# First edge stage of a graph network: scalars stacked with their scaled copy for one message product, edge attributes loaded earlier in the queue's step

## What was changed

The turned scalars of the source rows are written twice, into partitions 0 to 63 and 64 to 127 of one tile (`hT_s`): ScalarE first copies the gathered scalars twice side by side (`twin`), and the transpose of 64 columns becomes one of 128. VectorE scales the upper half in place by the distance, and the two 64-row products (`Wm_ss` with the scaled scalars, `Lm_s` with the plain ones) become one 128-row product with the two weights stacked. The distance is broadcast to 128 partitions, not 96. In SyncE's step the attribute loads for the next group go ahead of the last spreads and the clears.

```diff
-        raw_s = ctx.enter_context(nc.sbuf_tensor("w_raw_s", [S0, 160], F32))
+        raw_s = ctx.enter_context(nc.sbuf_tensor("w_raw_s", [2 * S0, 160], F32))
...
-        load(raw_s[:, 0:64], W["Wm_ss"])
-        load(raw_s[:, 64:128], W["Lm_s"])
-        load(raw_s[:, 128:160], W["Wm_sv"])
+        load(raw_s[S0:2 * S0, 0:64], W["Wm_ss"])
+        load(raw_s[0:S0, 64:128], W["Lm_s"])
+        load(raw_s[0:S0, 128:160], W["Wm_sv"])
...
-        vec = sb("e0_vec", [P, TPG, 2, VD])
+        vec, twin = sb("e0_vec", [P, TPG, 2, VD]), sb("e0_twin", [P, TPG, 2, S0])
...
-        hT_s, hT_v = sb("e0_hT_s", [S0, GE]), sb("e0_hT_v", [VD, GE])
...
-        dist, dirs = sb("e0_dist", [VD, GE]), sb("e0_dirs", [VD, GE])
+        hT_s, hT_v = sb("e0_hT_s", [2 * S0, GE]), sb("e0_hT_v", [VD, GE])
+        far_v, dir_v, turn_v = sb("e0_far_v", [VD, GE]), sb("e0_dir_v", [VD, GE]), sb("e0_turn_v", [VD, GE])
+        dist, dirs = sb("e0_dist", [2 * S0, GE]), sb("e0_dirs", [VD, GE])
...
-                    sp.dma_start(dist[:, :], DR["ea_t"][3, at].partition_broadcast(VD)).then_inc(attr_loaded, 16)
+                    sp.dma_start(dist[:, :], DR["ea_t"][3, at].partition_broadcast(2 * S0)).then_inc(attr_loaded, 16)
...
                 def step(o, c, n, n2):
+                    if n:
+                        attributes(*n)
                     if c:
                         spread_x_v(*c, 1)
                         spread_a_v(*c, 3)
                         clear(*c)
-                    if n:
-                        attributes(*n)
...
-                    nc.vector.tensor_tensor(far_s[:, :], hT_s[:, :], dist[0:S0, :], ALU.mult)
-                    nc.vector.tensor_tensor(far_v[:, :], hT_v[:, :], dist[:, :], ALU.mult)
+                    far_s = hT_s[S0:2 * S0, :]
+                    nc.vector.tensor_tensor(far_s, far_s, dist[S0:2 * S0, :], ALU.mult)
+                    nc.vector.tensor_tensor(far_v[:, :], hT_v[:, :], dist[0:VD, :], ALU.mult)
...
+                    nc.scalar.copy(twin[:, :, :, :], bcast(rows[b][:, :, 1, 0:S0], 2, 2))
...
-                    nc.scalar.copy(out, x[0:(VD if k % 2 else S0), 0:GE]).then_inc(ring_freed, 1)
+                    nc.scalar.copy(out, x[0:(S0, VD, 2 * S0, VD)[k], 0:GE]).then_inc(ring_freed, 1)
...
+                        elif k:
+                            ins = nc.tensor.transpose(x[0:2 * S0, j * P:(j + 1) * P],
+                                                      twin[:, j, :, :].rearrange("p k u -> p (k u)"), eye)
...
-                    nc.tensor.matmul(x[S0:2 * S0, 0:GE], ws[:, 0:S0], far_s[:, :], start=True, stop=False)
-                    nc.tensor.matmul(x[S0:2 * S0, 0:GE], ws[:, S0:2 * S0], hT_s[:, :], start=False, stop=False)
+                    nc.tensor.matmul(x[S0:2 * S0, 0:GE], ws[:, 0:S0], hT_s[:, :], start=True, stop=False)
```

More of the change, by code:

```diff
@@ L200, in stage_weights @@
         by8, by4 = "p (v j) -> p j v", "p (b v j) -> p b j v"
-        moves = [(ws[:, 0:S0].rearrange("p (j v) -> p j v", j=8), raw_s[:, 0:S0].rearrange(by8, j=8), 1 / 8),
-                 (ws[:, S0:2 * S0].rearrange("p (j v) -> p j v", j=8), raw_s[:, S0:2 * S0].rearrange(by8, j=8), 1 / 8),
+        moves = [(ws[S0:2 * S0, 0:S0].rearrange("p (j v) -> p j v", j=8), raw_s[S0:2 * S0, 0:S0].rearrange(by8, j=8), 1 / 8),
+                 (ws[0:S0, 0:S0].rearrange("p (j v) -> p j v", j=8), raw_s[0:S0, S0:2 * S0].rearrange(by8, j=8), 1 / 8),
                  (wv[:, 0:S0].rearrange("p (j v) -> p j v", j=8), raw_v[:, 0:S0].rearrange(by8, j=8), r32 / math.sqrt(3)),
@@ L206, in stage_weights @@
         for i in range(3):
-            moves.append((ws[:, 2 * S0 + 32 * i:2 * S0 + 32 * i + 32].rearrange("p (j v) -> p j v", j=4),
-                          raw_s[:, 2 * S0:2 * S0 + V0].rearrange(by8, j=4), 1 / 8))
+            moves.append((ws[0:S0, S0 + 32 * i:S0 + 32 * i + 32].rearrange("p (j v) -> p j v", j=4),
+                          raw_s[0:S0, 2 * S0:2 * S0 + V0].rearrange(by8, j=4), 1 / 8))
         for k in range(8):
@@ L616, in stage_edges0 @@
         rows = [sb(f"e0_rows{b}", [P, TPG, 2, D]) for b in range(2)]
-        vec = sb("e0_vec", [P, TPG, 2, VD])
+        vec, twin = sb("e0_vec", [P, TPG, 2, VD]), sb("e0_twin", [P, TPG, 2, S0])
         sT = [sb(f"e0_sT{b}", [2 * S0, GE]) for b in range(2)]
         xT_v, aT_v = sb("e0_xT_v", [VD, GE]), sb("e0_aT_v", [VD, GE])
-        hT_s, hT_v = sb("e0_hT_s", [S0, GE]), sb("e0_hT_v", [VD, GE])
-        far_s, far_v, dir_v, turn_v = (sb("e0_far_s", [S0, GE]), sb("e0_far_v", [VD, GE]), sb("e0_dir_v", [VD, GE]),
-                                       sb("e0_turn_v", [VD, GE]))
-        dist, dirs = sb("e0_dist", [VD, GE]), sb("e0_dirs", [VD, GE])
+        hT_s, hT_v = sb("e0_hT_s", [2 * S0, GE]), sb("e0_hT_v", [VD, GE])
+        far_v, dir_v, turn_v = sb("e0_far_v", [VD, GE]), sb("e0_dir_v", [VD, GE]), sb("e0_turn_v", [VD, GE])
+        dist, dirs = sb("e0_dist", [2 * S0, GE]), sb("e0_dirs", [VD, GE])
         x_s, a_s = sb("e0_x_s", [128, 4, GE]), sb("e0_a_s", [128, 8, GE])
@@ L1031, in turn @@
                             ins = nc.tensor.transpose(x[0:VD, j * P:(j + 1) * P], vec[:, j, k // 2, :], eye)
+                        elif k:
+                            ins = nc.tensor.transpose(x[0:2 * S0, j * P:(j + 1) * P],
+                                                      twin[:, j, :, :].rearrange("p k u -> p (k u)"), eye)
                         else:
-                            ins = nc.tensor.transpose(x[0:S0, j * P:(j + 1) * P], rows[b][:, j, k // 2, 0:S0], eye)
+                            ins = nc.tensor.transpose(x[0:S0, j * P:(j + 1) * P], rows[b][:, j, 0, 0:S0], eye)
                     ins.then_inc(ring_made, 1)
@@ L1040, in message @@
                     ws, wv = T["w_msg_s"], T["w_msg_v"]
-                    nc.tensor.matmul(x[S0:2 * S0, 0:GE], ws[:, 0:S0], far_s[:, :], start=True, stop=False)
-                    nc.tensor.matmul(x[S0:2 * S0, 0:GE], ws[:, S0:2 * S0], hT_s[:, :], start=False, stop=False)
+                    nc.tensor.matmul(x[S0:2 * S0, 0:GE], ws[:, 0:S0], hT_s[:, :], start=True, stop=False)
                     nc.tensor.matmul(x[S0:2 * S0, 0:GE], wv[:, 0:S0], dir_v[:, :], start=False, stop=True).then_inc(ring_made, 1)
                     pe.wait_ge(ring_freed, ring_at(c, "msg", 0))
-                    nc.tensor.matmul(ps_ring[vector_bank(c, b, 0)][0:VD, 0:GE], ws[:, 2 * S0:2 * S0 + VD], hT_s[:, :], start=True,
+                    nc.tensor.matmul(ps_ring[vector_bank(c, b, 0)][0:VD, 0:GE], ws[0:S0, S0:S0 + VD], hT_s[0:S0, :], start=True,
                                      stop=True).then_inc(p1_made, 1)
@@ L1777, in gnn_kernel @@
         "ident": [128, 128], "halves": [128, S0], "earlier": [P, P], "spare": [P, 1], "eps": [NP, 1], "a_all": [NP, node_chunks(N) * RPC],
-        "ea": [P, NT, 4], "w_pair": [128, 40, 64], "w_vec": [128, 8, 128], "w_msg_s": [S0, 2 * S0 + VD],
+        "ea": [P, NT, 4], "w_pair": [128, 40, 64], "w_vec": [128, 8, 128], "w_msg_s": [128, S0 + VD],
         "w_msg_v": [VD, S0 + 2 * VD], "eye_out": [VD, VD],
```

## What the kernel has to compute

```python
xj = node_features[col]
s = xj[:, :64]
v = xj[:, 64:].reshape(e, 32, 3)
m0 = s @ Wm_ss * dist * INV8 + jnp.einsum('eui,ei->eu', v, r_vec) @ Wm_vv * (INV_SQRT3 * INV_SQRT32)
m1 = (s @ Wm_sv)[:, :, None] * r_vec[:, None, :] * INV8 + jnp.einsum('eui,uw->ewi', v, Wm_vs) * dist[:, :, None] * INV_SQRT32
m0 = m0 + s @ Lm_s * INV8
m1 = m1 + jnp.einsum('eui,uw->ewi', v, Lm_v) * INV_SQRT32
msg = jnp.concatenate([m0, m1.reshape(e, 96)], axis=-1)
agg = jax.ops.segment_sum(msg, row, num_segments=n)
a0, a1 = agg[:, :64], agg[:, 64:].reshape(n, 32, 3)
u0 = jnp.einsum('nu,nv,uvw->nw', xs, a0, Wu_ss) * INV64 + jnp.einsum('nui,nvi,uvw->nw', xv, a1, Wu_vv) * (INV_SQRT3 * INV32)
u1 = jnp.einsum('nu,nvi,uvw->nwi', xs, a1, Wu_sv) * INV_SQRT2048 + jnp.einsum('nui,nv,uvw->nwi', xv, a0, Wu_vs) * INV_SQRT2048
```

## Baseline

| what | value |
|---|---|
| time, median of 3 runs | 5384.02 us (5356.97 to 5414.71) |
| the profiled execution's own time | 5364.0 us |
| its span | 5362.2 us |
| TensorE matmul busy | 4673.9 us, 87% of the span |
| VectorE busy | 3819.5 us, 71% |
| GpSimd busy | 3682.8 us, 69% |
| ScalarE busy | 1496.6 us, 28% |
| between 2000 and 3000 us: TensorE, VectorE, GpSimd, ScalarE busy | 937.24, 789.98, 765.87, 102.86 us |
| the same stretch: mean granted clock of TensorE, DMA share | 0.96, 0.70 |

### One profiled run, no edit

The page is one execution under the profiler, slowest core; times in us unless marked ns, Lnnn a source line. Parts: engine busy times, 40 slices in busy tenths (PEclk is TensorE's granted clock), DMA queues, the critical chain, the costliest instruction groups (busy, mean ns, idle before and its releaser), DMA issues. The chain is left out here.

```text
span 5362.2 us, 76910 instructions
## 1 busy us (share of the span) xinstructions
PE 4673.9 (87%) x23337; PEld 2128.6 (40%) x23337; DVE 3819.5 (71%) x6065; ACT 1496.6 (28%) x3216; POOL 3682.8 (69%) x2051
## 2 busy tenths in 40 slices
PE   4886899999999999999999999999957777786999
PEld 3664222222222222222222222222236767674665
DVE  4885787777777777887777877787834444444887
ACT  4553011111111111111111111111046666654775
POOL 1223777777777777777777777777647777774666
PEclk9777899999999999999999999999977777787999
DMA  6886766676766677666676667766624333436886
GB/s 193 291 292 197 179 172 172 171 171 169 169 172 169 171 170 173 171 169 172 171 171 172 172 169 173 170 170 166 147 51 62 60 63 61 63 47 221 308 309 227
DMA packets 620052, 897.80 MB, mean 167 GB/s; under 512 B 211382, under 2 KB 563297, under 8 KB 619966
## 3 DMA queue, kind: packets, MB, share of 16 engines
q1 hardware_dynamic: 402063, 809.96, 53.4%
q0 software_dynamic: 214400, 85.00, 11.1%
q10 hardware_dynamic: 3503, 1.79, 0.2%
HBM read 653.65 MB, written 241.31 MB: 167 GB/s over the span
## 5 line engine op out<-in xcount | busy, mean ns | idle before, releaser
L819 POOL TENSOR_TENSOR e_duoP<-e_x_v,e_a_v 128x1000 f32<-128x1000 f32 x400 | 1070.7, 2992 | 36.7 <-PE e_ps_u L1017 36.3
L1017 PE MATMUL e_ps_u<-e_duoD,t_w_pair 128*64 128x500 f32 x3200 | 823.5, 616 | 175.8 <-DVE e_duoD L883 172.0
L875 DVE TENSOR_TENSOR e_duoD<-e_x_s,e_a_s 128x1000 f32<-128x1000 f32 x600 | 704.2, 1215 | 163.2 <-PE e_ps_u L1017 155.1
L811 POOL TENSOR_TENSOR e_duoP<-e_x_s,e_a_s 128x1000 f32<-128x1000 f32 x200 | 469.9, 2350 | 426.0 <-PE e_ps_u L1017 383.1
L908 DVE TENSOR_TENSOR e_prod<-e_ps_y,e_a_v 128x1500 f32<-128x1500 f32 x400 | 683.4, 1709 | 94.3 <-PE e_ps_r L1072 90.9
L908 DVE TENSOR_TENSOR e_prod<-e_ps_y,e_x_v 128x1500 f32<-128x1500 f32 x400 | 681.6, 1704 | 0.0
L1017 PE MATMUL e_ps_u<-e_duoP,t_w_pair 128*64 128x500 f32 x2400 | 628.9, 617 | 16.6 <-POOL e_duoP L811 16.1
L834 POOL DMA_INDIRECT x<-e_total,e_put x200 | 462.4, 2312 | 240.2 <-DMA x<-e_total,e_put 113.0
L1061 PE MATMUL e_ps_y<-e_sT,t_w_vec 64*128 64x500 f32 x1600 | 459.2, 663 | 3.5 <-DVE e_prod L908 3.4
L1072 PE MATMUL e_ps_r<-e_prod,t_sum_x 128*32 128x500 f32 x2400 | 445.4, 634 | 9.3 <-DVE e_prod L908 9.3
L1072 PE MATMUL e_ps_r<-e_prod,t_sum_a 128*32 128x500 f32 x2400 | 415.5, 595 | 28.8 <-DVE e_prod L908 28.8
(11 more groups left out here) (200 smaller groups left out, 8117.3 us busy)
## 6 DMA issues: line engine op xcount, KB each, us to landing
e_a_v<-a_v SPq DMA_DIRECT2D x600, 250.0 KB
e_a_s<-a_s SPq DMA_DIRECT2D x400, 250.0 KB
e_x_v<-x_v SPq DMA_DIRECT2D x300, 250.0 KB
e_x_s<-x_s SPq DMA_DIRECT2D x200, 250.0 KB
n_pre<-agg SPq DMA_DIRECT2D x49, 768.0 KB, 6.6
n_odd<-agg_odd SPq DMA_DIRECT2D x49, 768.0 KB, 7.6
agg<-e_zero SPq DMA_DIRECT2D x200, 187.5 KB
agg_odd<-e_zero SPq DMA_DIRECT2D x200, 187.5 KB
```

The costliest lines, as they stand in the source:

```text
L811: nc.gpsimd.tensor_tensor(out[:, :, :], bcast(x_s[:, k, :], 1, 2), a_s[:, 2 * m:2 * m + 2, :], ALU.mult).then_inc(made_p, 1)
L819: nc.gpsimd.tensor_tensor(out[:, :, :], bcast(x_v[:, i, k, :], 1, 2), a_v[:, i, 2 * m:2 * m + 2, :], ALU.mult).then_inc(made_p, 1)
L875: nc.vector.tensor_tensor(out[:, :, :], bcast(x_s[:, k, :], 1, 2), a_s[:, 2 * m:2 * m + 2, :], ALU.mult).then_inc(made_d, 1)
L1017: ins = nc.tensor.matmul(ps_u[half, 0:GE], T["w_pair"][:, first + n, :], x[:, n, :], start=(q == 0), stop=(q == len(BOTH) - 1))
```

## Timing with the edit

About level: a run takes 0.48% less time than it did.

The changed kernel takes 5343.95 us (median of 9 runs, 5340.31 to 5348.74) against 5380.64 us for the kernel before in the same comparison (9 runs). The ratio, as estimated from the runs of both, is 0.9952, 95% interval 0.9933 to 0.9971: half a per cent faster, where about 5 per cent was forecast. (The two medians alone lie 36.69 us apart, 0.7%.) The profiled execution's span is 5342.7 us.

A forecast was written before the change was run, and what follows sets the result against it. TensorE and VectorE together were taken to bound the first edge stage's 66.4 us period; gains of 5.6 and 4.7 to 6.6 us were taken as 5.9 us, over 49 periods 289 us: 5384 to about 5095 us, range 5020 to 5200.

The forecast's parts named there:

- all of the 4.68 us: VectorE, first edge stage: the wait from 2049.45 to 2054.13 belongs to the attributes alone; VectorE gains 4.7 to 6.6 us.
- the step that was read: First edge stage, the period of about 66.4 us where VectorE stood 7.69 us on the attributes, until 2054.13.
- 3.60 us of idle time: TensorE, once per period of the first edge stage: idle until VectorE releases it; all 3.60 us given back.
- 0.93 us of slow matmuls: TensorE: four matmuls behind the idle take 1.94 us, elsewhere 1.01 us; at least 0.93 us given back.
- The message product that went, 1.05 us: TensorE, first edge stage: one message product of two goes, giving back 1.05 us a period.
- The forecast of 5.9 us a period: First edge stage: the gain taken for each period of about 66.4 us, 289 us over 49 periods.
- both engines had to shrink: First edge stage: TensorE's and VectorE's times must both shrink for the period to shrink.
- its own terms on TensorE gave 5.6 us: TensorE, per period: 3.60 us idle, at least 0.93 us slow matmuls and 1.05 us message product, together 5.6 us.
- The rival that was feared: Earlier attributes push the last six vector spreads back some 1.8 us; each period grows, near 5470 us; slower given 0.03.

## Review

### Why the prediction was wrong

**The outcome and its main cause.** The change made the kernel 0.5% faster (5343.95 us, ratio 0.9952), where about 5095 us were forecast. The gain is the stacking's: with the stacking alone, the ratio was 0.9933 (0.9908 to 0.9958). The earlier attribute loads, from which most of the gain was to come, gave nothing: alone their ratio was 1.001 (0.998 to 1.0039). VectorE's first scaling product used to wait for the attributes until near the end of GpSimd's pair of vector products, and in 36 of 46 groups was then held until that pair had ended. With the attributes there in time, it is held until the end of that pair all the same: idle plus busy time at this product is 8.45 us a group before and 8.40 us after.

**The step that failed.** The prediction held that all of the 4.68 us between ScalarE's last copy and the start of the first scaling product belonged to the attributes, so that VectorE would gain 4.68 us and more. It looked at the last wait and not at what stood right behind it: a hold by GpSimd was no term of its sum, and it measured 5.16 - 0.68 = 4.48 us a group in the changed kernel. The product has two operands in SBUF, and GpSimd's two products ran from 2048.93 to 2054.24 us in the step that was read; the product ended 0.56 us after them before the change, and 0.56 us after them again in the changed kernel. The trace before had the sign of it: the product's mean is 1492 ns and its median 1334 ns, where the undisturbed instruction takes 0.67 us. In 36 of 46 groups it was already being held after the attributes had landed, and ended 0.54 us after a GpSimd product; the step that was read is one of the other ten.

**That GpSimd's products are the cause** rests on two runs and on the ends in the traces. With the scaling products reading PSUM in place of SBUF, nothing else changed, the first of them took 682 ns in place of 5164 and the kernel 5295.33 us (ratio 0.9859). With GpSimd's second product made to wait for VectorE's first, the product took 2916 ns and the kernel 5286.95 us (0.984). With both, the kernel took 5224.08 us (0.9728). In the changed kernel each of 46 scaling products ended 0.55 us after a GpSimd product, and in the kernel before, where the start varied with the attributes, each of the 36 held ones did so 0.54 us after. The other explanations fall: the old form of the product, in its own tile and in the lower partitions, took 5185 ns too, and the DMA traffic was there when it took 682 ns (DMA share 0.71 and 0.72).

The Trainium skill states the rule, in the page "SBUF — State Buffer", section "Who interferes with whom": a VectorE instruction with two SBUF inputs contends with a GpSimd instruction that reads SBUF, and one with at most one SBUF input does not. The traces agree: 5164 ns with two, 682 ns with one. The Trainium skill also says, in the section "Summary: rules for kernel authors" of the same page, that of two such instructions the second to issue is blocked until the first finishes. Here the product was held longer, until the second of two GpSimd products had ended, 5.30 us for the pair.

**The terms on TensorE.** The forecast counted 3.60 us of idle time and 0.93 us of slow matmuls as given back; neither was, since VectorE released TensorE no sooner (3.65 us idle and 1.94 us for the four matmuls after the change). The message product that went, 1.05 us, was real: VectorE's wait for the message fell from 121.1 to 78.4 us over the 46 groups between 650 and 3700 us, 0.93 us a group. Over 49 periods that is 46 us, of which the time shows 5380.64 x 0.0048 = 26 us by the ratio, interval 16 to 36 us (the medians differ by 37 us).

**The step size, even without the hold.** The forecast of 5.9 us a period took VectorE's time at the scaling product as lost to the step one for one. With that product at 0.68 us in each group, by both edits, the kernel stood at 5224 us, not 5095 us: VectorE's four vector products of a step then met GpSimd's and grew by 4.1 us together. The sum had also taken 5.9 us although both engines had to shrink and its own terms on TensorE gave 5.6 us. A step of 66.4 - 5.9 = 60.5 us would have left TensorE no idle time: with both edits a step took 64.4 us (47 scaling products from 685.8 to 3649.4 us), and TensorE was busy for 94% of it (2628.84 of 2800 us), 60.5 us.

**What held.** The loads, issued 16.8 us ahead of the product, no longer keep it waiting. ScalarE's added copy of the scalars took 0.62 us in the timeline, and no wait on that run's list ends with it. The rival that was feared, spreads pushed back until they make the period longer, did not come: the earlier loads alone gave a ratio of 1.001 (0.998 to 1.0039), where that rival's time of about 5470 us would be 1.016.

### What to carry to other kernels

Before a wait is priced, look at what would stop the same instruction at the moment at which it would start without the wait: here GpSimd's rows in the same microseconds. An instruction whose mean time lies well above its shortest (here 1492 against 671 ns) may be held by something, and such a hold shows as busy time, not as idle time. Where VectorE and GpSimd work on SBUF side by side, let the product on the critical path read one operand from PSUM, or time GpSimd's products around it, and then check which later product is held in its place.

### What the runs showed of the hardware

- A 64x500 product of VectorE with both operands in SBUF took 5.2 us while two GpSimd products ran, and 0.68 us with one operand in PSUM. The hold outlasted the first of the two GpSimd products.
- A held product of VectorE ended at a fixed distance behind a GpSimd product: 0.55 us for the 64x500 product (all 46 in the changed kernel), 1.05 to 1.07 us for the 128x1000 vector products (all 98 held ones there). That is about 0.12 us less than each takes undisturbed, 0.67 and 1.18 us, as if it ran only when GpSimd's product was over.
- A wait added to GpSimd made the changed kernel faster, 5286.95 against 5343.95 us (ratios to the kernel before 0.984 and 0.9952): VectorE's held product fell from 5164 to 2916 ns.
- Removing one such hold moved it: VectorE's vector products went from 2204 to 3232 ns on average with the scaling products freed and GpSimd's second product delayed.
